# Decoder layer on one core: layernorm rows and query parts moved between engines, two value pieces of a cross group joined, query stack loaded in two sets

**Profile.** The page is one execution under the profiler, slowest core; times in us unless marked ns, Lnnn a source line. Parts: engine busy times, 40 slices in busy tenths (PEclk is TensorE's granted clock), DMA queues, the critical chain, the costliest instruction groups (busy, mean ns, idle before and its releaser), DMA issues.

```text
span 213.4 us, 4411 instructions
## 1 busy us (share of the span) xinstructions
PE 198.2 (93%) x1562; PEld 153.6 (72%) x1562; DVE 160.9 (75%) x421; ACT 131.9 (62%) x308; POOL 91.2 (43%) x133
## 2 busy tenths in 40 slices
PE   7999998999799798697979999999898999999993
PEld 7788776777667575564646566566576899999993
DVE  2578688657659996379999999998994677458752
ACT  2465468669748838168868989988696532362320
POOL 7599017687456566604999700000120003611422
PEclk9999999999999999998899999999999999999999
DMA  6960748999546114024003300000000000000000
GB/s 169 386 172 3 197 49 99 121 108 109 60 57 178 65 30 107 15 60 166 0 0 96 54 3 0 2 3 2 0 3 0 5 0 3 0 0 28 0 0 25
DMA packets 10876, 12.67 MB, mean 59 GB/s; under 512 B 880, under 2 KB 8816, under 8 KB 10784
## 3 DMA queue, kind: packets, MB, share of 16 engines
q1 hardware_dynamic: 10040, 11.28, 26.5%
q10 hardware_dynamic: 720, 0.93, 1.3%
q0 software_dynamic: 96, 0.20, 0.5%
HBM read 10.96 MB, written 1.44 MB: 58 GB/s over the span
## 4 chain that ended last, share of the span: by engine, by line
PE 71%; DVE 17%; issue 5%; ACT 5%; POOL 1%; POOLq 0%; DVEq 0%; ACTq 0%
PE ps L897 12%; PE ps L858 9%; PE ps L918 7%; PE ps L835 6%; PE ps L785 6%; PE ps L674 5%; PE ps L801 5%; PE ps L817 5%; PE ps L757 4%; DVE q_t L1123 4%; PE ps L646 3%; PE ps L687 3%; DVE low L1113 3%; ACT prob L562 2%; PE ps L875 2%
## 5 line engine op out<-in xcount | busy, mean ns | idle before, releaser
L1123 DVE CUSTOM_DVE_ANT_0 q_t<-ps,mask_add 128x512 f32<-128x512 f32 x64 | 41.3, 683 | 5.3 <-PE ps L817 4.0
L457 POOL TENSOR_TENSOR prob<-prob,rec 128x512 f32<-128x512 f32 x32 | 32.7, 1049 | 28.3 <-DVE rec L1176 28.3
L562 ACT ACTIVATE prob<-ps,low 128x256 f32<-128x256 f32 x64 | 29.7, 490 | 11.7 <-DVE low L1113 11.7
L596 ACT ACTIVATE q_t<-q_t,low 128x512 f32<-128x512 f32 x44 | 29.3, 717 | 7.4 <-DVE low L1123 7.4
L392 POOL TENSOR_TENSOR rstd<-var_eps,minus_half 128x2 f32<-128x2 f32 (+1 forms) x5 | 3.9, 773 | 61.0 <-DVE var_eps L984 60.9
L858 PE MATMUL ps<-ident,q_t 128*128 128x128 f32 x176 | 24.1, 278 | 3.9 <-DVE place_o L1219 1.4
L858 PEld LDWEIGHTS ps<-ident,q_t 128*128 128x128 f32 x176 | 20.1, 143 | 10.1 <-issue 4.0
L1113 DVE TENSOR_REDUCE low<-ps 128x2 f32<-128x512 f32 x32 | 20.5, 681 | 7.9 <-PE ps L757 7.9
L582 ACT ACTIVATE q_t<-ps 128x512 f32<-128x512 f32 x18 | 10.6, 599 | 21.0 <-PE ps L897 21.0
L817 PE MATMUL ps<-k_stack,q_stack 72*128 72x512 bf16 x64 | 19.4, 390 | 1.8 <-issue 1.8
L801 PE MATMUL ps<-ident,prob 128*128 128x128 f32 x128 | 18.0, 278 | 2.1 <-DVE prob_t L1180 2.1
(11 more groups left out here) (166 smaller groups left out, 430.3 us busy)
## 6 DMA issues: line engine op xcount, KB each, us to landing
k_stack<-k_dram SPq DMA_DIRECT2D x9, 256.0 KB
q_stack<-q_dram SPq DMA_DIRECT2D x6, 192.0 KB
wg<-in_L_ffn_w_gate SPq DMA_DIRECT2D x1, 1024.0 KB, 24.8
wu<-in_L_ffn_w_up SPq DMA_DIRECT2D x1, 1024.0 KB, 36.1
k_dram<-prob SPq DMA_DIRECT2D x1, 768.0 KB, 3.6
w_in<-in_L_attn_Wq ACTq DMA_DIRECT2D x2, 256.0 KB, 5.6
context<-in_ctx SPq DMA_DIRECT2D x1, 512.0 KB, 5.8
w_in<-in_L_attn_Wv SPq DMA_DIRECT2D x1, 512.0 KB, 7.5
```

The costliest lines, as they stand in the source:

```text
L457: nc.gpsimd.tensor_tensor(pr, pr, rec1[:, s % 2, r, :].unsqueeze(2).to_broadcast([P, C, S]), ALU.mult).then_inc(s_norm1, 1)
L562: e = nc.scalar.activation(prob1[:, s % 3, r, c * S:(c + 1) * S], ps[:, 2 * (s % 2) + r, c * S:(c + 1) * S], ACT.Exp, bias=low1[:, s % 2, ...
L596: nc.scalar.activation(prob2[n % 3][:, c, :], score2[n % 2][:, c, :], ACT.Exp, bias=low2[:, n % 2, c:c + 1], scale=-1.0).then_inc(s_exp2, 1)
L1123: nc.vector.tensor_tensor_reduce(out=score2[n % 2][:, c, :], in0=ps[:, 2 * (n % 2) + c, :], in1=mask_add[:, c, :], scale=1.0, scalar=3e38, ...
```

**Timings so far.**

| | before |
|---|---|
| median of three runs | 215.52 us (213.54 to 216.35) |
| the profiled execution | 215.22 us, span 213.4 us |
| TensorE matmul busy | 198.2 us (93%) |
| VectorE busy | 160.9 us (75%) |
| ScalarE busy | 131.9 us (62%) |
| GpSimd busy | 91.2 us (43%) |
| granted TensorE clock, mean | 0.99 |
| chain that ended last | TensorE 71%, VectorE 17%, issue 5%, ScalarE 5%, GpSimd 1% |

**Task.**

```python
def reference(x, ctx_1024, mask, ...):
    x = x + attn(layernorm(x), Wq, bq, Wk, bk, Wv, bv, Wo, bo)        # softmax over the query axis of k q^T
    x = x + xattn(layernorm(x), ctx_1024, ctx_1024, mask, ...)        # 16 heads of 8, 512 keys
    x = x + ffn(layernorm(x), gate_w, w_gate, w_up, w_down, ws_gate, ws_up, ws_down)
    return x
```

**Modification.** For every layernorm but the first, GpSimd computes the variance plus epsilon, its power and the normalised rows; VectorE keeps the residual and the statistics. The query of batch 0 is scaled, split and rounded by VectorE in place in its PSUM bank, at an earlier point of its order (before the second reciprocals of the pair). For batch 1 VectorE only scales it, and GpSimd makes the three parts. The query stack is loaded in two sets, heads 0 to 3 and heads 4 to 15, with a semaphore each. The third and fourth value piece of cross groups 0 to 5 stand in one head step, the third one step later than before. On GpSimd the rows are normalised ahead of the division of the same step.

```diff
--- before.py
+++ after.py
@@ -61,9 +61,8 @@
 LAST_G = N_SELF + N_CROSS + LAG_T + 1
 BETWEEN = {
     11: [("residual", 0, 0)],
-    12: [("x_hat", 0, 0), ("turn", 0, 0), ("turned", 0, 0), ("q", 0, 0), ("parts", 0, 0)],
+    12: [("turn", 0, 0), ("turned", 0, 0), ("q", 0, 0), ("parts", 0, 0)],
     N_SELF + 3: [("residual", 1, 0)],
-    N_SELF + 4: [("x_hat", 1, 0)],
     N_SELF + 5: [("turn", 1, 0)],
     N_SELF + 6: [("turned", 1, 0)],
     N_SELF + 7: [("q", 1, 0)],
@@ -72,7 +71,6 @@
     N_SELF + 24: [("turned_o2", 0, 0)],
     N_SELF + 25: [("wo2", 0, 0)],
     N_SELF + 26: [("residual2", 0, 0)],
-    N_SELF + 27: [("x_hat2", 0, 0)],
     N_SELF + 28: [("turn2", 0, 0)],
     N_SELF + 29: [("turned2", 0, 0)],
     N_SELF + 30: [("gate", 0, 0)],
@@ -83,7 +81,7 @@
 
 VALUES2 = {}
 for k in range(B * NG):
-    later = {B * NG - 2: (1, 1, 2, 2), B * NG - 1: (0, 0, 0, 0)}.get(k, (1, 1, 2, 3))
+    later = {B * NG - 2: (1, 1, 2, 2), B * NG - 1: (0, 0, 0, 0)}.get(k, (1, 1, 3, 3))
     for kc in range(KC):
         VALUES2.setdefault(HG * (k + 1) + LAG_T + later[kc], []).append((k, kc))
 
@@ -100,7 +98,6 @@
     1: [("weights", 0, 0)],
     3: [("turn_o2", 1, 0), ("turned_o2", 1, 0)],
     4: [("wo2", 1, 0), ("residual2", 1, 0)],
-    5: [("x_hat2", 1, 0)],
     6: [("turn2", 1, 0), ("turned2", 1, 0)],
     7: [("gate", 1, 0)],
     8: [("shift", 1, 0), ("gate_exp", 1, 0)],
@@ -117,6 +114,8 @@
     WO1.setdefault(max(NP + p - p % 2 + 4, 14 + p // 2), []).append((1, p))
 
 O1_BANK = (O_BANK, PT_BANK)
+
+QSETS = ((0, 4), (4, H2))
 
 
 def cycle(g):
...
...
@@ -356,10 +355,12 @@
                 sp.wait_ge(s_qparts, b + 1)
                 load(q2_dram[b].rearrange("i r t -> r i t"), q2_parts[:, :, :], d_qdram[b])
                 sp.wait_ge(d_qdram[b], 16)
-                for j in range(PARTS):
-                    r = j * PARTS * HD2
-                    load(q2_stack[r:r + PARTS * HD2, :, b * S:(b + 1) * S],
-                         q2_dram[b].rearrange("i (d h) t -> (i d) h t", d=HD2), d_qstack[b])
+                rows = q2_dram[b].rearrange("i (d h) t -> (i d) h t", d=HD2)
+                for i, (first, last) in enumerate(QSETS):
+                    for j in range(PARTS):
+                        r = j * PARTS * HD2
+                        load(q2_stack[r:r + PARTS * HD2, first:last, b * S:(b + 1) * S],
+                             rows[:, first:last, :], d_qstack[b][i])
                 if b == 0:
 
                     sp.wait_ge(s_pv1, N_SELF)
@@ -389,14 +390,25 @@
             def reciprocal_std(k, first, count):
 
                 pool.wait_ge(s_var, k + 1)
-                nc.gpsimd.tensor_tensor(rstd[:, first:first + count], var_eps[:, first:first + count],
-                                        minus_half[:, first:first + count], ALU.pow).then_inc(s_rstd, 1)
+                if k >= 1:
+                    link(nc.gpsimd.tensor_scalar(var_eps[:, first:first + count], mean_var[:, first:first + count, 1],
+                                                 EPS, None, ALU.add))
+                return nc.gpsimd.tensor_tensor(rstd[:, first:first + count], var_eps[:, first:first + count],
+                                               minus_half[:, first:first + count], ALU.pow)
+
+            def normalise(k, src, first):
+
+                link(reciprocal_std(k, first, C))
+                for c in range(first, first + C):
+                    ins = nc.gpsimd.tensor_scalar(x_hat[:, c, :], src[:, c, :], mean_var[:, c, 0:1],
+                                                  rstd[:, c:c + 1], ALU.subtract, ALU.mult)
+                ins.then_inc(s_xhat, 1)
 
             nc.gpsimd.memset(v2[:, :, :, HD2 + 1:CW], 0.0)
             nc.gpsimd.memset(v2[:, :, :, HD2:HD2 + 1], 1.0).then_inc(s_const, 1)
             for e in range(NE):
                 nc.gpsimd.memset(rank[:, :, e], float(NE - e)).then_inc(s_const, 1)
-            reciprocal_std(0, 0, NC_)
+            reciprocal_std(0, 0, NC_).then_inc(s_rstd, 1)
             pool.dma_start(bo1[:, :], a["L0_attn_bo"].rearrange("(o n) -> o n", o=1).to_broadcast([P, D])).then_inc(d_bo, 16)
             pool.dma_start(bo2[:, :], a["L0_xattn_bo"].rearrange("(o n) -> o n", o=1).to_broadcast([P, D])).then_inc(d_bo, 16)
             pool.dma_start(bv2[:, :, :], a["L0_xattn_bv"].rearrange("(o h d) -> o h d", o=1, d=HD2)
@@ -444,6 +456,16 @@
                     nc.gpsimd.tensor_tensor(v2[:, c, :, 0:HD2], v2[:, c, :, 0:HD2], bv2[:, :, :], ALU.add
                                             ).then_inc(s_v2, 1)
 
+            def split_queries2():
+
+                pool.wait_ge(s_q2t, 1)
+                pool.wait_ge(d_qdram[0], 16)
+                link(nc.gpsimd.tensor_copy(q2_parts[:, 0, :], q2_t[:, :]))
+                link(nc.gpsimd.tensor_tensor(q2_rest[:, :], q2_t[:, :], q2_parts[:, 0, :], ALU.subtract))
+                link(nc.gpsimd.tensor_copy(q2_parts[:, 1, :], q2_rest[:, :]))
+                nc.gpsimd.tensor_tensor(q2_parts[:, 2, :], q2_rest[:, :], q2_parts[:, 1, :], ALU.subtract
+                                        ).then_inc(s_qparts, 1)
+
             def add_bo2(b):
                 pool.wait_ge(s_x1, b + 1)
                 for c in range(b * C, (b + 1) * C):
@@ -459,6 +481,11 @@
 
             for g in range(LAST_G + 2):
                 n = g - N_SELF
+                for kind, b, _ in BETWEEN.get(g, ()):
+                    if kind == "residual":
+                        normalise(1 + b, x1, b * C)
+                    elif kind == "residual2":
+                        normalise(3 + b, x2, b * C)
                 if g < N_SELF:
                     divide1(g)
                 if 4 <= g < 4 + B:
@@ -467,15 +494,13 @@
                     add_bv2(B * (g - 14), B)
                 for kind, b, _ in BETWEEN.get(g, ()):
                     if kind == "residual":
-                        reciprocal_std(1 + b, b * C, C)
                         add_bo2(b)
-                    elif kind == "residual2":
-                        reciprocal_std(3 + b, b * C, C)
                     elif kind == "turned2":
                         split_tokens(b)
+                    elif kind == "parts" and b == 1:
+                        split_queries2()
                 if 0 <= n - SPLIT_N < 2 * (NE + 1):
                     split_weights(n - SPLIT_N)
-            reciprocal_std(4, C, C)
             for i in range(N_FFN):
                 b, k = divmod(i, NE + 1)
                 for kind, row, _ in FFN_BETWEEN.get(i + LAG_D, ()):
@@ -488,6 +513,9 @@
                         pool.wait_ge(s_acc, b * (NE - 1) + k - 1)
                     sums = acc[:, b * C:(b + 1) * C, :]
                     nc.gpsimd.tensor_tensor(sums, sums, y_part[k % 2], ALU.add).then_inc(s_acc, 1)
+                for kind, row, _ in FFN_BETWEEN.get(i + LAG_D, ()):
+                    if kind == "residual2":
+                        normalise(3 + row, x2, row * C)
         @block.scalar
         def _(act):
             act.dma_start(x_in[:, C:NC_, :], a["x"][:, C:NC_, :]).then_inc(d_x, 16)
@@ -806,8 +834,9 @@
                 b, h = divmod(n, H2)
                 if n == 0:
                     pe.wait_ge(d_kstack, 16 * PARTS * PARTS)
-                if h == 0:
-                    pe.wait_ge(d_qstack[b], 16 * PARTS)
+                for i, (first, _) in enumerate(QSETS):
+                    if h == first:
+                        pe.wait_ge(d_qstack[b][i], 16 * PARTS)
                 for c in range(C):
                     if n >= 2:
                         pe.wait_ge(s_low2, C * (n - 2) + c + 1)
@@ -980,13 +1009,13 @@
                 link(ins)
                 for c in range(first, first + count):
                     ins = nc.vector.bn_aggr(mean_var[:, c, :], stats[:, c, :])
+                if k >= 1:
+                    ins.then_inc(s_var, 1)
+                    return
                 link(ins)
                 nc.vector.tensor_scalar(var_eps[:, first:first + count], mean_var[:, first:first + count, 1],
                                         EPS, None, ALU.add).then_inc(s_var, 1)
-
-            def normalise(k, src, first, count):
-
-                dve.wait_ge(s_rstd, k + 1)
+                dve.wait_ge(s_rstd, 1)
                 for c in range(first, first + count):
                     ins = nc.vector.tensor_scalar(x_hat[:, c, :], src[:, c, :], mean_var[:, c, 0:1],
                                                   rstd[:, c:c + 1], ALU.subtract, ALU.mult)
@@ -994,14 +1023,20 @@
 
             dve.wait_ge(d_x, 32)
             statistics(0, x_in, 0, NC_)
-            normalise(0, x_in, 0, NC_)
-
-            def split(full, rest_, parts):
-
-                link(nc.vector.tensor_copy(parts[:, 0, :], full))
-                link(nc.vector.tensor_tensor(rest_, full, parts[:, 0, :], ALU.subtract))
-                link(nc.vector.tensor_copy(parts[:, 1, :], rest_))
-                return nc.vector.tensor_tensor(parts[:, 2, :], rest_, parts[:, 1, :], ALU.subtract)
+
```

(37 more changed lines are left out.)

**Outcome.** Change in run time: -3.3%.

| | before | after |
|---|---|---|
| median | 214.97 us (213.54 to 216.35, 4 runs) | 207.69 us (207.64 to 208.12, 4 runs) |
| ratio | | 0.967, 95% interval 0.960 to 0.974 |
| span of the profiled execution | 213.4 us | 205.9 us |
| TensorE busy | 198.2 us (93%) | 195.0 us (95%) |
| VectorE busy | 160.9 us | 152.7 us |

The account below looks back on a forecast made before the run. TensorE was taken to bound most of the kernel, with VectorE bounding about 94 to 117 us. Terms 3.0 + 2.5 + 0.3 + 0.4 = 6.2 us, from 215.5 to 209.3 us, range 206.5 to 212.8.

Parts of the forecast that it names:

- the crossing: Crossing into cross-attention: 1.8 us of waiting for the query stack and about 1.2 us of earlier delay go, 3.0 us gained.
- the joined pieces: Six cross groups: joining two value pieces spares 0.14 us each, 0.8 us; counted 0.3 us, as TensorE may wait for copies.
- the crowded stretch: About 94 to 117 us, bound by VectorE: 3.2 us of its work leaves, counted as 2.5 us gained.
- the third layernorm: Third layernorm: its normalised rows leave VectorE in a crowded place, 0.4 us gained.
- The way to a slower end: Three layernorms: GpSimd brings division, turn and query late by some 2 us each, about 217 us; chance of slower 0.04.

**Why the prediction was right.**

**The time and the main cause.** 209.3 us were predicted, from 215.5 us, and 207.69 us measured, against 214.97 us for the kernel before. The kernel became faster because two stretches in which TensorE, which bounds most of it, waited for others became shorter: the crossing from self-attention to cross-attention by 2.7 us, and the stretch behind it, where VectorE was busy without a break, by 3.05 us (both as differences between the same events in the two traces). Two more places add little: 0.34 us lost in the steady groups of four heads, 0.94 us gained around the layernorm of batch 0 ahead of the experts (the third that changed). That is 6.34 us, against a predicted sum of 6.2 us. That the sums meet so closely is luck: the terms for the crossing and for the joined pieces were too large, those for the crowded stretch and the third layernorm too small, and this cancels. The remaining 1.2 us between the two profiled spans (213.4 and 205.9 us) is a stand of TensorE of 1.1 us ahead of the changed places, which in other kernels' traces is 0 to 2.7 us; the prediction neither had it nor could have it.

**The crossing: size right (3.0 us predicted, 2.7 measured), its split not.** The prediction added 1.8 us of waiting for the query stack and 1.2 us from earlier query parts. It had the parts done about 2 us sooner; counted from the same scores of TensorE they were 1.3 us sooner (10.32 us before, 9.05 us after). With the stack loaded whole and all else changed, TensorE again stood 1.63 us, 1.8 us were lost ahead of the first cross scores, and another 1.5 us behind them, where the granted clock fell to 0.50. So the two sets removed the wait; the earlier parts alone didn't. With the parts late and through SBUF, but the sets kept, 1.4 us were lost, all of it by TensorE waiting for VectorE's copies, none for the stack. So each part of the change counts, by another road: the sets by TensorE's wait for the stack, the parts by VectorE's time. The two losses, 1.8 and 1.4 us, are together more than the 2.7 us, so they can't be added.

**Why the parts are shorter.** Beside GpSimd's division the subtraction of 128x256 with both operands in SBUF takes VectorE 1.14 us, with one in PSUM 0.43 us; a cast takes up to 1.0 us from SBUF (one of the two before took 0.29 us) and 0.42 us from PSUM. With both operands in SBUF the last subtraction of the kernel before took 0.43 us too, just after the division had ended, so it is the division beside it that costs, not SBUF alone. The Trainium skill, SBUF — State Buffer, section "SBUF: two separate sides", says that an operation of VectorE with two SBUF inputs and one of GpSimd hold a shared pair of ports one after the other. By that rule the SBUF form waits for the division and the PSUM form doesn't; the trace agrees for the subtraction, 1.14 against 0.43 us. That this was worth part of the end, apart from the earlier place, is not shown: the run that had the one without the other lay between 207.66 and 209.82 us.

**The crowded stretch of VectorE: right (2.5 us predicted, 3.05 measured).** The prediction took the normalised rows and the query parts of batch 1, 3.2 us, off VectorE and let 2.5 us reach the end. With the rows back on VectorE the stretch was 1.16 us longer, for 1.13 us of operations. With the query parts of batch 1 back, in PSUM, the head step where they stand was 1.85 us longer. These two make 3.0 us, so nearly all of VectorE's removed time reached the end, where the prediction kept 0.7 us back. That second run lost 1.56 us more behind it, at a granted clock of 0.50.

**The step that missed: joining the value pieces.** The prediction took 0.14 us less for a pair than for two single pieces, and counted 0.3 us over the kernel. The pair is cheaper, but in an ordinary group the kernel is 0.17 us slower with it than with the pieces apart: 8.11 against 7.94 us. The step that lost its piece gets only 0.1 us shorter, down to 1.82 us, where VectorE's three operations set the pace, the step with the pair 0.24 us longer, and the chain goes from TensorE over to ScalarE's exponentials and VectorE's copy. Only around the third changed layernorm is the joined form ahead, by 0.65 us. The net is 0.15 us, and the two kernels' times (207.69 and 208.52 us) can't be told apart by their intervals. The prediction named the wait for VectorE's copy, but let it eat only part of the saving.

**The third layernorm: mechanism right, size off.** 0.4 us were predicted for the rows that leave VectorE there; with them back on VectorE the stretch was 0.73 us longer. This and the 0.65 us of the joined pieces overlap: the whole change gained 0.94 us there.

**The way to a slower end** was GpSimd's longer path at each changed layernorm, some 2 us each, to about 217 us. It exists, but costs 0.2 us at the one of batch 0 ahead of cross-attention (the run with the rows on VectorE was that much quicker there) and nothing at that of batch 1: GpSimd needs 2.7 us from the start of the variance plus epsilon to the last row, and TensorE waits 0.63 us for it, where in the run with the rows back it waited 0.66 us for VectorE's.

**The clock, which the prediction left out.** In the trace with the stack loaded whole (a wait of 1.63 us) and in that with the query parts of batch 1 on VectorE (1.85 us) the granted clock was 0.50, 1.2 GHz, for some 3 us behind the wait, and 1.5 us were lost each time. The Trainium skill, TensorE: Matmul & The Clock Gate, section "What's actually happening", says that the clock is gated by how busy TensorE has been; the trace agrees with that, 0.50 behind the wait and 1.00 ahead of it. But the kernel before stood 1.80 us ahead of the cross scores and kept 1.00, so the price of a wait can't be read from its length alone. Its own clock fell at another place, to 0.50 from 100 to 103 us:

```profile
101.00:102.00 1.00, 1.00 (x4) 0.46 (x3) 1.00 (x2) 0.84 (x2) 0.92 (x3) 0.50 0.00 0
```

There VectorE, busy throughout, set the pace: the head step took 2.88 us, as it did with the rows on VectorE and the clock at 1.00, so the fall cost next to nothing in this trace. Over many executions it may count: of 18 of the kernel before, 13 had a mean granted clock of 0.989 to 0.992, with a median of 215.9 us, and 5 had 0.998 or more, with 214.3 us, while all four of the changed kernel had 1.00. So up to some 1.5 us of the difference of the medians may be a clock that no longer falls; where it fell in those executions is not known.

**What to carry to other kernels.**

A first use that needs a quarter of a load should wait for a quarter of it: splitting the stack by heads took away a wait that earlier data alone didn't. Work moved off an engine is worth its full time in the stretch where that engine is busy without a break; there it came back one for one (1.13 us of operations, 1.16 us of the end), while where VectorE had room the same move cost 0.2 us. Joining two pieces made each cheaper and the steady loop slower, because the emptied step could not become shorter than another engine's part of it: look for that floor first.

**What was not expected of the hardware.**

TensorE stands in some executions ahead of one matmul near 57 us with no releaser in the profile: 1.08 us before, 0 in the changed kernel, 1.34 and 2.71 us in two others, at the same instruction. A write of the query parts of batch 0 to DRAM landed 3.9 us after its issue in the changed kernel, 3.5 us with the pieces apart, and 2.1 to 2.2 us in the kernel before and the four other traces that were read; it had no cost, as the first set still came in time. A tile of 128x128 normalised by GpSimd takes 0.79 us, an addition of the same shape by it 0.43 us.
